# Attention: zero matmuls into an unused PSUM bank wherever the filler gives TensorE less than 1.25 matmuls per score slot

**Profile.** The page is one execution under the profiler, slowest core; times in us unless marked ns, Lnnn a source line. Parts: engine busy times, 40 slices in busy tenths (PEclk is TensorE's granted clock), DMA queues, the critical chain, the costliest instruction groups (busy, mean ns, idle before and its releaser), DMA issues.

```text
span 2724.7 us, 29653 instructions; the slowest of 8 cores (2719.0 to 2724.7 us)
## 1 busy us (share of the span) xinstructions
PE 2173.3 (80%) x9896; PEld 730.1 (27%) x9896; DVE 552.8 (20%) x1263; ACT 2049.7 (75%) x2714; POOL 147.1 (5%) x202
## 2 busy tenths in 40 slices
PE   5877777878777877878677877767676799999998
PEld 2212121212111222112111212101011455555554
DVE  4322122222111222212122211101011211111111
ACT  2999999999999999999999999999997111111110
POOL 0000000000000000000100000000000111111101
PEclk9787686757677676767686758655565899999999
DMA  9999999999999999999700000030000588887874
GB/s 197 126 110 119 119 125 122 122 122 120 114 127 118 125 120 120 117 121 116 97 20 1 20 1 20 8 128 12 0 12 16 184 259 261 269 264 262 270 259 121
DMA packets 38877, 329.79 MB, mean 121 GB/s; under 512 B 8720, under 2 KB 9552, under 8 KB 26432
## 3 DMA queue, kind: packets, MB, share of 16 engines
q0 software_dynamic: 16000, 156.41, 48.5%
q1 hardware_dynamic: 22000, 171.30, 18.6%
q10 hardware_dynamic: 720, 0.08, 0.0%
HBM read 449.05 MB, written 157.63 MB: 223 GB/s over the span
## 4 chain that ended last, share of the span: by engine, by line
ACT 48%; PE 37%; issue 12%; DVE 1%; DMA 1%; another core or an unknown queue 0%; ACTq 0%; POOL 0%; DVEq 0%; SPq 0%; POOLq 0%
ACT EA L576 22%; ACT EB L576 21%; PE PS L510 10%; PE PS L530 10%; PE PS L459 8%; PE PS L288 4%; ACT EA L572 2%; ACT EB L572 2%; PE PS L415 1%; PE PS L309 1%; PE PS L390 1%; DMA XA<-x 1%; PE PS L493 0%; PE PS L405 0%
## 5 line engine op out<-in xcount | busy, mean ns | idle before, releaser
L459 PE MATMUL PS<-AR 64*128 64x512 bf16 x4096 | 1089.0, 519 | 455.4 <-ACT EA L576 245.5
L576 ACT ACTIVATE EA<-PS 128x1536 bf16<-128x1536 f32 x580 | 957.9, 1652 | 23.1 <-PE PS L459 22.2
L576 ACT ACTIVATE EB<-PS 128x1536 bf16<-128x1536 f32 x580 | 859.0, 1481 | 32.9 <-PE PS L459 27.3
L459 PEld LDWEIGHTS PS<-AR 64*128 64x128 bf16 x4096 | 171.3, 99 | 1141.8 <-issue 1139.6
L624 ACT ACTIVATE AR<-PS,B1C 128x320 bf16<-128x320 f32 x128 | 67.5, 527 | 472.7 <-PE PS L530 472.7
L288 PE MATMUL PS<-XLT,WR 128*128 128x512 bf16 x768 | 293.0, 470 | 8.9 <-DVE SA L767 3.9
L510 PE MATMUL PS<-WR,AR 128*128 128x512 bf16 (+1 forms) x1248 | 231.6, 380 | 6.8 <-ACT AR L624 6.8
L530 PE MATMUL PS<-AR,WR 128*128 128x320 bf16 x1600 | 221.6, 301 | 0.8 <-DVE AR L868 0.8
L530 PEld LDWEIGHTS PS<-AR,WR 128*128 128x128 bf16 x1600 | 157.1, 98 | 64.8 <-issue 3.0
L576 ACT ACTIVATION_READ_ACCUMULATOR EB<-PS 128x1 f32 x580 | 138.0, 238 | 0.0
L576 ACT ACTIVATION_READ_ACCUMULATOR EA<-PS 128x1 f32 x580 | 136.6, 236 | 0.0
(11 more groups left out here) (115 smaller groups left out, 1113.8 us busy)
## 6 DMA issues: line engine op xcount, KB each, us to landing
w1b<-w1t POOLq DMA_DIRECT2D x64, 1024.0 KB, 19.3
w2b<-w2t POOLq DMA_DIRECT2D x64, 1024.0 KB, 19.4
WR<-w2b SPq DMA_DIRECT2D x26, 2048.0 KB, 12.7
WR<-w1b SPq DMA_DIRECT2D x25, 2048.0 KB, 9.7
XA<-w1b SPq DMA_DIRECT2D x7, 2048.0 KB, 9.2
XA<-w2b SPq DMA_DIRECT2D x6, 2048.0 KB, 14.0
XA<-x SPq DMA_DIRECT2D x16, 512.0 KB, 54.3
XR<-x SPq DMA_DIRECT2D x16, 512.0 KB, 43.6
```

Source lines behind the costliest of these rows:

```text
L459: mm = e.matmul(PS[:, (n % 2) * 4 + i, :], kb[w % 2][hp:hp + 64, gb // 2, t0 * P:(t0 + 1) * P], QB[w % 2][hp:hp + 64, ga // 2, :], start=T ...
L576: e.activation(EO[n % 2][:, 0:size * 512], scores, AF.Exp, accum_out=ZC[:, w % 2, r, i:i + 1]).then_inc(aE, 1)
```

**Starting point.**

- median of 3 runs: 2727.75 us (2725.1 to 2727.87)
- profiled execution, span of the slowest core: 2724.7 us
- PE busy: 2173.3 us (80%)
- ACT busy: 2049.7 us (75%)
- mean granted TensorE clock, all 8 cores: 0.748 to 0.755
- score matmuls, L459: 4096, 1089.0 us busy, mean 519 ns
- exponentials, L576, into EA and EB: 580 of 1652 ns and 580 of 1481 ns

**Task.**

```python
def _L0_attn_ref(X_embed, W_q, b_q, W_k, b_k, W_v, b_v, W_o, b_o):
    heads = HEADS                                   # 16, d = 64, hid = 1024
    scale = 1.0 / np.sqrt(hid).astype(np.float32)
    Q = X_embed @ W_q + b_q
    K = X_embed @ W_k + b_k
    V = X_embed @ W_v + b_v
    Q = (Q * scale).reshape(n, heads, l, d)
    K = (K * scale).reshape(n, heads, l, d)
    V = V.reshape(n, heads, l, d)
    scores = jnp.einsum('neax,nebx->neab', Q, K)
    A = jax.nn.softmax(scores, axis=2)
    diag = jnp.diagonal(A, axis1=2, axis2=3)
    out = diag[..., None] * V
    return out.reshape(n, l, hid) @ W_o + b_o
...
x = x + _L0_attn_ref(_layernorm(x), ...)            # x is (2, 8192, 1024)
x = x + _L0_ffn_ref(_layernorm(x), ...)             # 8 experts, one chosen per token, 1024 -> 4096 -> 1024
```

**Patch.** A counter `owed` gains 1.25 for each score slot and loses what the filler steps cost. Behind the filler of a slot, while it is at least 1 and bank 3 is unused, a matmul of zeros (128 rows, 128 columns of weights, 512 columns) is written into bank 3 and 1 is taken off. Nobody reads it. While the last even slot has four banks, the debt is carried on. TensorE waits once for the zeros to have been written (`vI`).

```diff
--- before.py
+++ after.py
@@ -53,6 +53,10 @@
 
 
 SPARE = {3: 1.5, 4: 2.5}
+
+
+STEADY = 1.25
+OPEN_BANK = 3
 
 
 
@@ -434,7 +438,8 @@
                            proj(0, 1, 0), proj(0, 0, 6), swap_k(0, 0), diag(0, 0), proj(0, 0, 7)):
                 pass
             new_ring(ONE_BANK)
-            n = 0
+            e.wait_ge(vI, 1)
+            n, open_size = 0, 3
             for w in range(NR):
                 if w == 0:
                     first = chain(*[key(0, c) for c in range(1, DC + 1)], router_sums(),
@@ -442,7 +447,7 @@
                 else:
                     first = tail(w - 1, 3, w, 0)
                 fill = chain(first, *[tail(w, t, w, t + 1) for t in range(3)])
-                spare, hold = 0.0, 0
+                spare, hold, owed = 0.0, 0, 0.0
                 for r in range(64):
                     t0, gb = divmod(r, NG)
                     if r < NG and r % 2 == 0:
@@ -463,7 +468,10 @@
                             ga += 1
                         mm.then_inc(pSCR, 1)
                         n += 1
+                        if n % 2 == 1:
+                            open_size = size
                         spare = min(spare + SPARE[size], SPARE[size] + 1.0)
+                        owed = max(owed + STEADY, 0.0)
                         begun = False
                         while spare > 0 and r >= hold:
                             cost = next(fill, 0)
@@ -476,7 +484,13 @@
                                 break
                             else:
                                 spare -= cost
+                                owed -= cost
                                 begun = True
+
+
+                        while owed >= 1.0 and open_size == 3:
+                            e.matmul(PS[:, OPEN_BANK, :], IDB[:], ZERO[:], start=True, stop=True)
+                            owed -= 1.0
                 for _ in fill:
                     pass
             new_ring(ALL_BANKS)
```

**After the run.** New time over old: 1.0277, so slower.

| | before | after |
|---|---|---|
| median of the timed runs | 2727.28 us (2725.1 to 2727.87, 4 runs) | 2799.39 us (2794.91 to 2817.48, 4 runs) |
| ratio | 1 | 1.0277, 95% interval 1.0244 to 1.0309: slower |
| profiled execution, span of the slowest core | 2724.7 us | 2793.3 us |
| last exponential of attention ends | 2095.6 us | 2163.0 us |
| mean granted clock, all cores | 0.748 to 0.755 | 0.792 to 0.812 |

What follows compares the result with a forecast made beforehand. ScalarE was taken to set the pace in attention, losing time where filler meets TensorE's half clock. Recovering 38 of 53 us of waits gave 2727.75 - 38 = 2690 us, range 2668 to 2735 us.

Steps and rivals of the forecast that it cites:

- The step that ScalarE sets the pace, and that pauses at the half clock cost it nothing: In attention's filler pauses ScalarE is busy 20.00 of 20 us, although TensorE is granted only 0.50 of its clock.
- The time that could be gained: ScalarE's waits for scores in attention: about 48 us from 200 us on, about 5 us before; 53 us in all.
- The step that the half clock comes after stretches in which TensorE had little to do: In attention the loss lies where filler meets the half clock, which follows stretches with little TensorE work.
- the 38 us of gain: Waits of ScalarE in attention expected back from a faster TensorE: 38 of 53 us, nothing lost elsewhere.
- The step that the clock will rise and stay at 0.9 or more: With zeros TensorE is nearly always busy, so its clock in attention rises to 2.4 GHz and stays, 0.9 or more.
- The stretch at 0.98: A 20 us stretch with TensorE 14.69 us busy, about as much filler as the change guarantees; model for the clock staying up.
- The step that at the half clock 1.25 zeros (0.54 us) against 0.42 us of waiting do not quite fit: In score slots each zero costs 0.43 us at half clock, so the first slots after a pause are slightly late.
- bunched up to three: After a slot of four banks, up to three zeros come together, perhaps too uneven to lift the clock.
- strongest way to the other side: Zeros fail to lift the clock; some 500 unfilled slots each lengthen 0.12 us, about 60 us: 2790 us; slower given 0.16.

Runs made afterwards that it cites:

- the kernel with one or two only: The changed kernel with zeros issued only where one or two are due, dropped where three or more are (220 instead of 490): 2758.52 us, ratio to before 1.0100.

**Why the prediction was wrong.**

**The main cause.** The loss of 67 to 72 us comes from zero matmuls that stand two, three or four behind one score slot while TensorE runs at the half clock (1.2 GHz). There three or four take 1.46 or 1.89 us, the scores of the next slot start late, and ScalarE, which sets the pace, stands idle: 53.7 us behind 68 such groups of three or more, and 5.0 us behind 17 pairs. Its idle time in attention grew by 53.4 us on balance, and each of 85 additional waits took about 0.11 us more on top. Issuing only the groups of three or more, 285 of the 490 zeros, gave 1.0260 of the time before, against 1.0277 for all of them; issuing more zeros, 546, but never more than two behind a slot, gave 1.0052.

**The step that ScalarE sets the pace, and that pauses at the half clock cost it nothing.** Right, and it was the warning: it was busy 20.00 of 20 us there at 0.50. The zeros were put into the one part of attention that had nothing to gain. The time that could be gained was put at 53 us; it was 57.1 us over the whole of attention, whose end had been read 110 us too early. That slip had no part in the miss.

**The step that the half clock comes after stretches in which TensorE had little to do**, so that work in the pauses brings the filler to the full clock. This step failed, and with it the 38 us of gain. In the trace before, 53 of the 57 falls of the clock in attention came outside the long pauses (three or more slots in a row without filler). Of the 56.4 us that ScalarE waited for scores at the half clock with filler about them, 10.4 us stood where the filler had taken over the half clock from a long pause, and 46.0 us where the clock had fallen since. By an estimate from these rows, filling the long pauses could thus give back about 10 us at most, not 38. With zeros, 315 slots with filler still ran at the half clock and waited 55.2 us, against 336 and 56.4 us before: 1 us came back, and 5 us as the mean of all eight cores. With at most two zeros behind a slot and the clock full for 53% of attention, it was still 320 slots and 62.2 us, only 2.2 us of them taken over from a long pause. The same work leaves TensorE idle at one level and fills it at the other: ahead of a score slot with filler it stood idle for 0.39 us at 2.4 GHz and for 0.00 us at 1.2 GHz (medians, before the change). What exactly makes the clock fall stays open.

**The step that the clock will rise and stay at 0.9 or more.** The clock did rise with zeros, but fell again, 100 times in attention instead of 57; a stretch at the full clock lasted 6.8 us in the median, against 10.2 us before. Its share at full speed went from 36% to 47% of attention. The stretch at 0.98 that served as the model had 14.69 us of 20 busy; it was one 20 us stretch read as a steady state. The Trainium skill, "TensorE: Matmul & The Clock Gate", section "A second HAM failure mode: psum-queue depth-cycling", describes a matmul kernel that cycles through PSUM banks and has its clock swing between the two levels because TensorE idles for moments between groups. The traces agree in that: at the full clock TensorE idled before most slots, in the median 0.40 us without zeros and 0.45 us with them.

**The step that at the half clock 1.25 zeros (0.54 us) against 0.42 us of waiting do not quite fit.** The sum was right for the mean and was the wrong sum, because the mean never occurs; this is the second step that failed, as the forecast put the loss by it at nothing. One zero behind a slot fits (72 slots at the half clock, 0.0 us of waits), two cost about 0.3 us (17 slots, 5.0 us; in the kernel with one or two only, 54 slots, 16.6 us), and groups of three or more cost 0.8 us (68 slots, 53.7 us). They arise from the rule that no zero is issued while bank 3 is in use: two slots of five run up a debt, and the next one pays it. The prediction had seen "bunched up to three" (it was up to four) and gave it a place only as a reason why the clock might not rise; the price of a bunch, 3 x 0.43 us less the 0.42 us that fit, 0.87 us, was in its own numbers. As its strongest way to the other side it had 2790 us by 0.12 us in 500 slots: near the measured time by luck, as the route was another. What happened was 0.7 us in 85 slots.

**What to carry to other kernels.**

Before filling an engine's idle time to keep its clock up, find out whether the slow clock costs anything where it is idle and why it is slow where it does cost: here all but 0.3 us of the waits before the change stood with the filler, and 53 of the 57 falls of the clock came outside the long pauses. Padding has to fit the smallest slack at the slower clock, slot by slot and not on average; a counter that carries a debt over slots in which it may not pay turns a fitting mean into bunches that do not fit, so cap what one slot may be given. A busy share cannot tell this: ScalarE lost 2.34 us in 20 with TensorE at 14.34 us busy, in the kernel with groups of three or more only, and nothing with it at 13.71 before the change.

**What the runs showed of the hardware.**

- The granted clock can be lifted by matmuls of zeros that nobody reads: attention went from 36% of its time at 2.4 GHz to 47%, and to 53% with the zeros spread more evenly. It did not stay up in any of the kernels tried with zeros; it fell 60 to 100 times, against 57 before.
- The scores of three banks take 1.01 us at 1.2 GHz and 0.59 us at 2.4 GHz. Either is shorter than the 1.43 us from one exponential to the next, and in pauses at the half clock ScalarE was busy 20.00 of 20 us.
- An exponential that has to wait starts 1.54 us after its forerunner instead of 1.43 us, once the idle time is taken off (medians of the whole trace: 1.54 and 1.42 us), so 85 short waits cost about 9 us more than their sum.
- What makes the clock fall while scores and filler, or scores and zeros, are being issued without a break was not isolated, and a denser filling that would hold it was not tried.
